# A selective-scan kernel: operations moved behind odd scans, a third working bank, a new schedule

## The chip, the cores and the metric

One Trainium2 chip, one of its cores. The metric is the device time of one launch in microseconds (us), the median of the runs shown; a profile is one further execution, recorded instruction by instruction. Engines: TensorE (PE, with its weight loads as PEld), VectorE (DVE), ScalarE (ACT), GpSimd (POOL), SyncE (SP, which here only issues transfers).

## The reference

Input x is 8 rows (a batch) of 1024 steps by 128 features, fp32. First half:

```
x = x + norm(gated_sum(mamba(norm(x)), mamba on the reversed steps))
mamba: LayerNorm, x @ W_in (two halves xp and z of 256), causal convolution of 4 taps,
  silu; xp @ W_xproj gives dt (64), B (16), C (16) per step;
  delta = softplus(dt @ W_dt + b_dt)
  h[d,n] = exp(delta[d] * A[d,n]) * h[d,n] + delta[d] * B[n] * xp[d]   (one step of the scan)
  y[d] = sum over n of C[n] * h[d,n] + D[d] * xp[d];  y * silu(z) @ W_out + residual
```

d runs over 256, n over 16, so each step of each direction updates 4096 states. Second half: a mixture of 8 experts, the best 2 for each of the 8192 tokens, with a norm behind each expert and one at the end. The change touches only the first half (the function `mamba` of the kernel).

## The kernel before

**Tiling.** A row and direction is cut in two chunks of 512 steps; the four of them (forward 0 and 1, backward 0 and 1) are the units u = 0 to 3 of a row. A unit's 4096 states are 32 groups of 128 partitions, and one group of one unit is a **slot**: 128 slots to a row, 1024 in all. The scan runs along the free axis (512 steps). Units 0 and 2 start from zero and save their last column for the second chunk; units 1 and 3 start from that column (`carry`).

**One slot.** ACT makes the decay exp(delta*A) into `da` (`decay`, L668). PE transposes the product u*B of that group into PSUM, `bb` (`turn_back`, L1082, four transposes). DVE scans, `hs <- da, bb` (`scan`, L887). After every second (odd) scan POOL multiplies both new groups by C in one instruction over 1024 columns (`two_groups`, L471), in units 0 and 2 behind a small copy of the last column (L467). PE sums four groups at a time over n into the PSUM tile `Y` (`reduce`, L1099). `hs` is a ring of HRING = 8 groups, so the scan of slot s waits until the reduction of slot s-8 is done; `bb` and `da` are rings of DEEP = 4.

**Once in a unit**, for a later unit: four taps times x (`product_x`, L1027), bias and tanh and silu, the product with W_xproj (`product_dbl`, L1045), B transposed (`turn_b`), the product with W_dt (`product_delta`), softplus on ACT with two table loads, `softplus_sum` (DVE, L855), `softplus_residue` (POOL, L444), `make_delta` (DVE, L860), `make_u` (POOL, L453), z (`product_z`, L1039), the transposition of u, and 64 products of u with B (`times_b`: 48 on ACT, L655; 16 on DVE, L871, 256 columns each). At the unit's end `gate_y` (L896) and the product with W_out (`product_out`) whose result ACT moves to `fbT` (`take_out`, L676). Once in a row: statistics, the gated sum (L904 to L910, with `sum_directions` on POOL, L479), the final norm (`normalise_sum`, L930, eight DVE instructions) and `make_x3` (L936).

**Order.** Nothing is scheduled at run time. Each engine runs a loop over slots, and a `step` says by hand what it issues in which slot: `unit(-36)` means "36 slots ahead of the unit's first", `whole(148)` "148 slots behind the row's first". All engines run this program in order and meet at semaphores. Most of the once-in-a-unit work uses the two PSUM banks of one tile `W`, which it hands on from user to user. PSUM is full: four banks `bb`, two `Y`, two `W`.

**DVE operations whose operands all lie in SBUF** are L871, L855, L860, L930 and L936. All others of DVE in the scan phase read PSUM, or are statistics with one input. L871 stands in the slots 0 to 3 of every eight, one in each; L860 in the slots 13 and 14 of a unit.

Of the kernel before, what the change touches and what calls it, by code (L numbers as in the profile page):

```python
# [29 lines left out]
P = 128  # L30
# [3 lines left out]
CH = 512  # L34
# [7 lines left out]
LAG = 4  # L42
# [30 lines left out]

def directed(ap, direction):
    return ap if direction == 0 else ap[:, ::-1]
# [24 lines left out]
FIRST, LAST = -72, 124  # L100
# [7 lines left out]
def mamba(nc, ctx, ident, cols, mhalf, x, ln_w, ln_b, W_in, b_in, conv_w, conv_b, W_xproj, W_dt,  # L108
# [32 lines left out]
    tok = sb("tok", [P, TILES, DM])  # L141
    x2T = sb("x2T", [P, STEPS + 2 * PAD])
# [33 lines left out]
    bb = pb("bb", [P, DEEP, CH])  # L176
# [29 lines left out]
    x2_turned = sig("x2_turned", 1)  # L206
    x2T_ready = sig("x2T_ready", 1)
# [45 lines left out]
    a4_turned = sig("a4_turned", 1)  # L253

    sum_copied = sig("sum_copied", 1)
# [44 lines left out]
    def _(sp):  # L300
# [74 lines left out]
        def step(b, s, before, after):  # L375
            unit, whole, slot = clock(b, s, before, after)
            for half in range(NH):
                if at := unit(-6 + 4 * half):
                    spread_delta(*at, half)
                if at := unit(-18 + half):  # L380
                    store_delta(*at, half)
# [7 lines left out]
            if (row := whole(190)) is not None:  # L389
                load_residual(row)  # L390
            if (row := whole(242)) is not None:
                store_x3(row)
            if (row := whole(250)) is not None:
                sp.wait_ge(x3_stored.sem, x3_stored.at(row, 16))
                sp.sem_inc(sp_ticks.sem, 1)
# [10 lines left out]
    def _(pool):  # L406
# [85 lines left out]
        def step(b, s, before, after):  # L492
            unit, whole, slot = clock(b, s, before, after)
            for half in range(NH):
                if at := unit(-21 + half):
                    softplus_residue(*at, half)
                if at := unit(-18 + 2 * half):
                    make_u(*at, half)
            for c in range(NCH):
                if (row := whole(147 + GROUPS * c)) is not None:  # L500
# [3 lines left out]
            if (row := whole(223)) is not None:  # L504
# [14 lines left out]
    def _(act):  # L519
# [8 lines left out]
        nc.scalar.activation(halfbg[:, :], cols[:, C_BG:C_BG + 1], ACT.Copy).then_inc(sum_copied.sem, 1)  # L528
        act.wait_ge(sum_copied.sem, 1)
# [20 lines left out]
        def evacuate_x2(b):  # L550
            act.wait_ge(x2_turned.sem, x2_turned.at(b, 1))
            act.wait_ge(z_mm.sem, z_mm.at(b, 0))
            nc.scalar.activation(x2T[:, PAD:PAD + STEPS], W[:, :, :].rearrange("p a t -> p (a t)"),
                                 ACT.Copy).then_inc(x2T_ready.sem, 1)
# [9 lines left out]
        def make_x2(b, tiles):  # L564
            if tiles[0] == 0:
                act.wait_ge(rstdA.sem, rstdA.at(b, 10))
                act.wait_ge(x3_ready.sem, x3_ready.at(b - 2, 0))
# [35 lines left out]
        def take_bt(b, u):  # L603
            act.wait_ge(bt_mm.sem, bt_mm.at(b, u + 1))
            act.wait_ge(b_made.sem, b_made.at(b, GROUPS * (u - 1)))
            nc.scalar.activation(BT[:, u % 2].rearrange("p t n -> p (t n)"), W[:, 1, 0:4 * NS], ACT.Copy) \
# [28 lines left out]
        def softplus_ln(b, u):  # L635

            act.wait_ge(u_ready.sem, u_ready.at(b, NH * u))
# [33 lines left out]
        def take_out(b, u):  # L671
# [4 lines left out]
            nc.scalar.activation(fbT[:, d, CH * c:CH * c + CH], W[:, 1, :], ACT.Identity,  # L676
                                 bias=cols[:, C_BOUT + d:C_BOUT + d + 1]).then_inc(fb_ready.sem, 1)

        def gate(b, c):
# [3 lines left out]
            nc.scalar.activation(tg[:, :], W[:, 0, :], ACT.Tanh, bias=halfbg[:, 0:1], scale=0.5) \  # L683
                .then_inc(tg_ready.sem, 1)

        def take_sum(b, next_row):
            act.wait_ge(a4_turned.sem, a4_turned.at(b, 1))
            if next_row:
                act.wait_ge(x2_turned.sem, x2_turned.at(b + 2, 1))
            else:  # L690
                act.wait_ge(x3_ready.sem, x3_ready.at(b, 0))
            nc.scalar.activation(tok[:, :, :].rearrange("p t d -> p (t d)"), W[:, :, :].rearrange("p a t -> p (a t)"),
                                 ACT.Copy).then_inc(sum_copied.sem, 1)

        def step(b, s, before, after):
# [9 lines left out]
            if at := unit(-37):  # L705
                conv(*at, 0)
            if at := unit(-35):
                tanh_x(*at, 0)
            if at := unit(-34):
                conv(*at, 1)  # L710
            if at := unit(-32):
                tanh_x(*at, 1)
            if at := unit(-29):
                take_dbl(*at)
            if at := unit(-27):
                take_bt(*at)
                absolute(*at, 0)
            if at := unit(-26):
                rectified(*at, 0)
            if at := unit(-25):  # L720
                absolute(*at, 1)
                rectified(*at, 1)
# [6 lines left out]
            if at := unit(-22):  # L729
                softplus_back(*at)  # L730
                gate_z(*at, 0)
            if at := unit(43):
                take_out(*at)
            if at := unit(-21):
                nc.scalar.preload_act_table_set("exp_and_others")
            if at := unit(-19):
                gate_z(*at, 1)
            if at := unit(-18):
                tanh_z(*at)
            if at := unit(-15):  # L740
                take_u(*at, 0)
            if at := unit(-13):
                take_u(*at, 1)
# [5 lines left out]
            for c in range(NCH):  # L749
                if (row := whole(150 + GROUPS * c)) is not None:  # L750
                    gate(row, c)
            if (row := whole(-43)) is not None:
                evacuate_x2(row)
            if (row := whole(215)) is not None:
                take_sum(row, after)

        for s in range(FIRST, -40):
            step(0, s, False, True)
        act.wait_ge(made["prep_dve"].sem, PREP_DVE)
        for s in range(-40, SLOTS):  # L760
# [10 lines left out]
    def _(dve):  # L771
# [103 lines left out]
        def scan(b, s):  # L875
# [3 lines left out]
            if u % 2 == 1:  # L879
                at = d * GROUPS + g  # L880
                if g % 2 == 0:
# [6 lines left out]
                                         directed(bb[:, s % DEEP, :], d), initial, ALU.mult, ALU.add) \  # L888
# [10 lines left out]
        def gated_sum(b, c):  # L899

            V = W[:, 1, :]
            dve.wait_ge(value_mm.sem, value_mm.at(b, c + 1))
            dve.wait_ge(sfb_ready.sem, sfb_ready.at(b, c + 1))
            nc.vector.scalar_tensor_tensor(V, V, cols[:, C_BV:C_BV + 1], sfb[:, :], ALU.add, ALU.subtract) \  # L904
# [3 lines left out]
            nc.vector.scalar_tensor_tensor(V, tg[:, :], 1.0, V, ALU.add, ALU.mult).then_inc(gated_ready.sem, 1)  # L908
            dve.wait_ge(gated_ready.sem, gated_ready.at(b, c + 1))
            nc.vector.scalar_tensor_tensor(a4[:, CH * c:CH * c + CH], sfb[:, :], 2.0, V, ALU.mult, ALU.add) \  # L910
# [1040 lines left out]
```

## Time and profile before

| | us |
|---|---|
| median of 3 runs | 2789.18 (2783.96 to 2791.08) |
| profiled execution, its time | 2794.86 |
| its span, first to last instruction | 2793.1 |
| first scan starts | 73.49 |
| last scan ends | about 2172 |
| one row of four units in the middle | 266.2 |

The scan phase is about 2099 us of it, eight rows of 128 slots; the rest is the set-up, and the experts behind it. Busy time is that in which an engine executes; DVE records of neighbours overlap by about 0.08 us, so a DVE instruction of 0.32 us delays the next by 0.24.

### The profile page before, as it was taken

The numbers are of one execution on the slowest core, as the hardware profiler recorded it, in microseconds if no ns is written. First come the engines' busy times: TensorE is split into PE (matmuls) and PEld (weight loads), VectorE is DVE, ScalarE is ACT, GpSimd is POOL, SyncE is SP. The second block draws the span as 40 slices with busy tenths as digits, with TensorE's granted clock in tenths as the row PEclk, the third lists the DMA queues.
The fourth block names the chain that finished last, engine by engine and source line by source line (L and its number), as shares of the span: only waits on it lengthen the run. The fifth ranks groups of instructions, "written<-read, shape, count | busy, mean of one in ns | idle before, by whom it ended". The sixth has DMA issues, their size and how long they took to land. (4 is left out here: it accounts for less than half of the span.)

```text
span 2793.1 us, 41175 instructions
## 1 busy us (share of the span) xinstructions
PE 2040.5 (73%) x10777; PEld 1215.8 (44%) x10777; DVE 2213.1 (79%) x3360; ACT 2071.8 (74%) x4136; POOL 1876.1 (67%) x1436
## 2 busy tenths in 40 slices
PE   4777787778777877887787778777877524999930
PEld 2433443344344433443344444343444323999920
DVE  3888898989898989898988898888899554555753
ACT  4988898889888988888798889888987111566621
POOL 1677677767776776777677767766777355654776
PEclk8888999888998998899889989988897655999965
DMA  7322222222222222232222222222222335777832
GB/s 247 79 59 54 54 65 62 54 62 69 62 57 63 62 61 65 64 75 66 65 65 62 54 62 62 64 54 61 58 66 56 94 119 187 245 250 238 272 97 64
DMA packets 157573, 256.74 MB, mean 92 GB/s; under 512 B 24348, under 2 KB 66520, under 8 KB 157016
## 3 DMA queue, kind: packets, MB, share of 16 engines
q1 hardware_dynamic: 148888, 225.11, 29.1%
q0 software_dynamic: 8192, 16.79, 2.1%
q10 hardware_dynamic: 256, 12.06, 1.3%
q8 instruction: 101, 1.65, 0.3%
q14 instruction: 136, 1.11, 0.1%
HBM read 199.33 MB, written 66.60 MB: 95 GB/s over the span
## 5 line engine op out<-in xcount | busy, mean ns | idle before, releaser
L471 POOL TENSOR_TENSOR hs<-hs,Crep 128x1024 f32<-128x1024 f32 x512 | 1216.3, 2379 | 240.4 <-DVE hs L887 214.6
L1082 PEld LDWEIGHTS bb<-ident,uB 128*128 128x128 f32 x4096 | 521.5, 154 | 675.1 <-issue 379.6
L668 ACT ACTIVATE da<-Drep,negA 128x512 f32<-128x512 f32 x1024 | 731.4, 714 | 108.2 <-DVE hs L887 101.6
L1082 PE MATMUL bb<-ident,uB 128*128 128x128 f32 x4096 | 694.7, 303 | 109.5 <-DVE hs L887 97.2
L887 DVE TENSOR_TENSOR_SCAN hs<-da,bb 128x512 f32<-128x512 f32 x512 | 610.0, 1207 | 134.2 <-PE Y L1099 90.9
L887 DVE TENSOR_TENSOR_SCAN hs<-da,carry,bb 128x512 f32<-128x512 f32 x512 | 641.2, 1267 | 83.4 <-PE Y L1099 65.7
L655 ACT ACTIVATE uB<-uT,BT 128x256 f32<-128x256 f32 x1536 | 688.1, 497 | 0.0
L871 DVE TENSOR_SCALAR uB<-uT,BT 128x256 f32<-128x256 f32 x512 | 356.5, 697 | 3.1 <-ACT uT L645 3.1
L1099 PE MATMUL Y<-hs,red 128*32 128x512 f32 x2048 | 309.3, 660 | 12.2 <-POOL hs L471 11.8
L1027 PE MATMUL W<-x2T,Wk 128*128 128x512 f32 x512 | 259.2, 612 | 5.7 <-DVE Wk L828 5.0
L1039 PE MATMUL W<-x2T,Wz 128*128 128x512 f32 x128 | 98.2, 861 | 173.9 <-ACT fbT L676 173.9
L444 POOL TENSOR_TENSOR w1p<-ex,w1p 128x512 f32<-128x512 f32 x64 | 95.8, 1497 | 183.5 <-ACT w1p L633 183.5
L1898 PEld LDWEIGHTS Ob<-wbuf,hT 128*128 128x128 f32 x1472 | 192.0, 191 | 16.1 <-ACT hT L1576 0.2
L1898 PE MATMUL Ob<-wbuf,hT 128*128 128x128 f32 x1472 | 193.4, 274 | 0.0
L467 POOL COPY carry<-hs 128x2 f32<-128x2 f32 x256 | 47.6, 186 | 208.2 <-DVE hs L887 208.1
L1888 PE MATMUL Hb<-xhi,w1s 128*128 128x512 f32 x368 | 160.8, 438 | 0.0
L1478 POOL DMA_INDIRECT xg_scratch<-xln,slot x128 | 128.5, 1004 | 43.4 <-issue 36.0
L1045 PE MATMUL W<-xp,Wdbc 128*96 128x512 f32 x128 | 90.7, 799 | 90.5 <-DVE xp L843 90.5
L1504 POOL DMA_INDIRECT ya<-yg_scratch,slot x128 | 128.9, 1007 | 36.9 <-issue 36.9
L1570 ACT ACTIVATE xhi<-Tx 128x512 fp32r<-128x512 f32 x46 | 27.5, 599 | 125.6 <-PE Tx L1874 122.8
L1757 DVE TENSOR_TENSOR Ob<-Ob,wbuf 128x512 f32<-128x512 f32 x46 | 32.1, 698 | 108.8 <-PE Ob L1898 108.8
L1576 ACT ACTIVATE hT<-Hb,wbuf 128x512 f32<-128x512 f32 x184 | 116.3, 683 | 0.0
(192 smaller groups left out, 2876.1 us busy)
## 6 DMA issues: line engine op xcount, KB each, us to landing
Drep<-delta_scratch SPq DMA_DIRECT2D x256, 256.0 KB, 4.6
Crep<-c_scratch SPq DMA_DIRECT2D x512, 64.0 KB, 2.1
w1s<-w1tab_scratch SPq DMA_DIRECT2D x46, 512.0 KB, 4.0
wbuf<-wtab_scratch SPq DMA_DIRECT2D x46, 450.0 KB, 4.7
delta_scratch<-lg SPq DMA_DIRECT2D x64, 256.0 KB, 2.0
xtile<-xg_scratch SPq DMA_DIRECT2D x46, 256.0 KB, 3.0
yg_scratch<-ytile SPq DMA_DIRECT2D x46, 256.0 KB, 2.3
xn<-in_L_attn_x SPq DMA_DIRECT2D x8, 512.0 KB, 6.9
```

The lines of the kernel that those rows point to most:

```text
L471: nc.gpsimd.tensor_tensor(h, h, Crep[:, r:r + 1, :].to_broadcast([P, 2, CH]), ALU.mult) \
L655: nc.scalar.activation(uB[:, r % 2, t, :, 32 * n:32 * n + 32], uT[:, u % 2, t, :].rearrange("p (g c) -> p g c", c=32), ACT.Copy, scale=BT[ ...
L668: nc.scalar.activation(da[:, s % DEEP, :], Drep[:, k, :], ACT.Exp, scale=negA[:, at:at + 1]) \
L871: nc.vector.tensor_scalar(uB[:, r % 2, t, :, 32 * n:32 * n + 32], uT[:, u % 2, t, :].rearrange("p (g c) -> p g c", c=32), BT[:, u % 2, t, ...
L887: nc.vector.tensor_tensor_scan(directed(hs[:, s % HRING, :], d), directed(da[:, s % DEEP, :], d), directed(bb[:, s % DEEP, :], d), initial ...
L1027: product = nc.tensor.matmul(W[:, half, :], Wk[:, d, k, P * half:P * half + P], x2T[:, at:at + CH], start=(k == 0), stop=(k == TAPS - 1))
L1082: last = nc.tensor.transpose(bb[:, s % DEEP, P * t:P * t + P], uB[:, r % 2, t, k, :], ident[:, :])
L1099: last = nc.tensor.matmul(Y[32 * q:32 * q + 32, half, :], red[:, :], hs[:, s % HRING, :], start=False, stop=(r == ROUNDS - 1), skip_group_ ...
L1478: nc.gpsimd.indirect_dma_start(out=xg[b], out_offset=bass.IndirectOffsetOnAxis(slot[:, b, k, t:t + 1], 0), in_=xln[:, b, t, :], in_offset= ...
L1504: nc.gpsimd.indirect_dma_start(out=ya[:, c % NF, k, j, :], out_offset=None, in_=yg[b], in_offset=bass.IndirectOffsetOnAxis(slot[:, b, k, t ...
L1888: last = nc.tensor.matmul(Hb[:, n % HB, :], w, xx[:, g % 2, :], start=(m == 0), stop=(m == 2))
L1898: last = nc.tensor.matmul(Ob[:, q, j, :], hT[:, n % HB, P * j:P * j + P], wbuf[:, k, E_W2 + DM * f:E_W2 + DM * f + DM], start=(f == 0 and ...
```

## The change

- `times_b` of DVE: instead of one instruction behind each of the scans 0, 1, 2, 3 of every eight slots, two behind scan 7 and two behind scan 1 (`-9 + 2i`, two products each), all odd.
- Other SBUF-only operations move to odd slots: `make_delta` from 13 and 14 to 13 and 15, `normalise_sum` from slots 4, 6, 8 and 10 of unit 3 to slots 9, 11, 13 and 15 of unit 2, two instructions in each, `make_x3` from slot 16 of unit 3 to slot 19 of unit 2. `softplus_sum` stays in slot 11.
- `bb` shrinks from four banks to three; the bank set free is a new tile `V`. `turn_x2`, `turn_b`, `product_out`, the gated sum and `turn_sum` use `V` in place of `W`; the transpositions of a whole row into two banks are now two halves into one. `turn_back` of a slot waits for the last scan that used its bank, as a rule three slots before; since 128 is no multiple of 3 a list `B_BUFFER` says which bank each slot has, with one irregular place at slots 41 to 43 of a row.
- `reduce` is issued one slot earlier (LAG 4 to 3) and ahead of the slot's `turn_back`, no longer behind it.
- The schedule of all engines is laid out anew: `product_x` in slots 22 to 25 of a unit, two taps each (before 24 to 26 and 28 to 30); `product_dbl` in 31 and 1 (before 0 and 2); `product_z` in 10 and 11 (before 9 and 12) and no longer waiting for `take_out`; `take_out` in 12 (before 11). The tail behind the last row takes 22 slots fewer (LAST 124 to 102). A new tile `ts` takes the gated sum, which no longer shares `tok`.

```diff
-LAG = 4
+LAG = 3
+SHIFT = GROUPS + 9
+B_BUFFER = [(s + SLOTS) % 3 if s < SHIFT else s % 3 for s in range(SLOTS)]
...
-    bb = pb("bb", [P, DEEP, CH])
+    bb = pb("bb", [P, 3, CH])
+    V = pb("V", [P, CH])
...
# ScalarE
-                    if at := unit(RSLOTS * r - 9 + i):
+                    if at := unit(RSLOTS * r - 10 + i):
...
# VectorE
-                for i in range(4):
-                    if at := unit(RSLOTS * r - 8 + i):
-                        for k in range(TD * i, TD * (i + 1)):
+                for i in range(2):
+                    if at := unit(RSLOTS * r - 9 + 2 * i):
+                        for k in range(2 * TD * i, 2 * TD * (i + 1)):
                             times_b(*at, r, k)
...
-                if at := unit(-19 + half):
+                if at := unit(-19 + 2 * half):
                     make_delta(*at, half)
...
-                if (row := whole(228 + 2 * k)) is not None:
+                if (row := whole(201 + 2 * k)) is not None:
                     normalise_sum(row, range(2 * k, 2 * k + 2))
...
-            if (row := whole(240)) is not None:
+            if (row := whole(211)) is not None:
                 make_x3(row)
...
# GpSimd
-                if at := unit(-18 + 2 * half):
+                if at := unit(-18 + 3 * half):
                     make_u(*at, half)
...
# TensorE
-            pe.wait_ge(h_ready.sem, h_ready.at(b, s - DEEP + 1))
+            own, before = b_buffer(s)
+            pe.wait_ge(h_ready.sem, h_ready.at(b, before + 1))
...
         def product_z(b, u, half):
-            if half == 1:
-                pe.wait_ge(fb_ready.sem, fb_ready.at(b, u - 1))
...
         def step(b, s, before, after):
+            for m in range(RSLOTS):
+                if at := unit(LAG + 3 + 4 * m):
+                    reduce(at[0], RSLOTS * at[1] + m)
             if at := slot(-2):
                 turn_back(*at)
...
-            for m in range(RSLOTS):
-                if at := unit(LAG + 3 + 4 * m):
-                    reduce(at[0], RSLOTS * at[1] + m)
-                for i, ks in enumerate(((0,), (1, 2), (3,))):
-                    if at := unit(-40 + 4 * half + i):
-                        for k in ks:
-                            product_x(*at, half, k)
+                for i in range(2):
+                    if at := unit(-42 + 2 * half + i):
+                        product_x(*at, half, 2 * i)
+                        product_x(*at, half, 2 * i + 1)
```

## Rows read from the trace of the kernel before

**Rows 1.** The page's span and busy time of each engine.
```profile
span 2793.1 us, 41175 instructions
PE 2040.5 (73%) x10777; PEld 1215.8 (44%) x10777; DVE 2213.1 (79%) x3360; ACT 2071.8 (74%) x4136; POOL 1876.1 (67%) x1436
```

**Rows 2.** Busy time in the units 0 to 3 of the fourth row.
```profile
core 0: us, PE busy (x) PEld busy (x) DVE busy (x) ACT busy (x) POOL busy (x), PEclk, DMA share, GB/s
862.87:927.07 64.20, 52.78 (x262) 28.74 (x263) 56.00 (x62) 58.05 (x110) 45.91 (x36) 0.87 0.19 51
927.07:993.70 66.63, 52.92 (x262) 27.00 (x262) 58.53 (x78) 58.50 (x110) 49.13 (x33) 0.92 0.32 75
993.70:1061.87 68.17, 51.43 (x274) 27.63 (x272) 59.45 (x74) 59.33 (x111) 48.11 (x38) 0.92 0.25 61
1061.87:1129.08 67.21, 50.27 (x246) 25.97 (x246) 60.91 (x67) 54.24 (x100) 46.68 (x23) 0.85 0.25 64
sum 266.21, PE 207.40 PEld 109.34 DVE 234.89 ACT 230.12 POOL 189.83; mean PE 51.85 PEld 27.33 DVE 58.72 ACT 57.53 POOL 47.46
```

**Rows 3.** DVE's groups in that row: busy us, mean ns | idle before, releasers.
```profile
L887 DVE TENSOR_TENSOR_SCAN hs<-da,carry,bb 128x512 f32<-128x512 f32 x64 | 80.3, 1267 | 10.1 <-PE Y L1099 8.1 <-issue 2.0
L887 DVE TENSOR_TENSOR_SCAN hs<-da,bb 128x512 f32<-128x512 f32 x64 | 76.3, 1207 | 18.2 <-PE Y L1099 12.6 <-issue 4.5 <-PE bb L1082 1.1
L871 DVE TENSOR_SCALAR uB<-uT,BT 128x256 f32<-128x256 f32 x64 | 44.1, 689 | 0.0
L860 DVE TENSOR_TENSOR lg<-lg,w1p 128x512 f32<-128x512 f32 x8 | 14.7, 1840 | 0.0
L930 DVE TENSOR_SCALAR tok<-tok,mvG,rsG 128x128 f32<-128x128 f32 x8 | 2.9, 396 | 0.0
```

**Rows 4.** Waits of PE in that row, total us, times, longest.
```profile
PE W L1039 <- ACT fbT L676: 23.3, 4, 7.2
PE W L1045 <- DVE xp L843: 10.6, 3, 4.0
```

**Rows 5.** All engines in order of time, unit 1, behind the scans 9 and 10.
```profile
947.24 0.33 DVE L871 TENSOR_SCALAR uB<-uT,BT 128x256 f32<-128x256 f32 x1
947.40 2.40 POOL L471 TENSOR_TENSOR hs<-hs,Crep 128x1024 f32<-128x1024 f32 x1 [1.91 <-DVE hs L887]
...
948.67 1.28 DVE L871 TENSOR_SCALAR uB<-uT,BT 128x256 f32<-128x256 f32 x1
```

**Rows 6.** The same view in the second row, unit 3, behind scan 16.
```profile
566.65 2.37 POOL L471 TENSOR_TENSOR hs<-hs,Crep 128x1024 f32<-128x1024 f32 x1
...
568.80 0.38 DVE L871 TENSOR_SCALAR uB<-uT,BT 128x256 f32<-128x256 f32 x1
...
568.98 1.32 POOL L453 TENSOR_TENSOR u<-lg,xp 128x512 f32<-128x512 f32 x1
569.10 2.29 DVE L936 TENSOR_TENSOR x<-tok,x 128x1024 f32<-128x1024 f32 x1
```

**Rows 7.** The same view in the fourth row, unit 2, behind scan 19.
```profile
1041.04 0.32 DVE L871 TENSOR_SCALAR uB<-uT,BT 128x256 f32<-128x256 f32 x1
...
1041.29 0.19 POOL L467 COPY carry<-hs 128x2 f32<-128x2 f32 x1 [1.45 <-DVE hs L887]
1041.55 2.38 POOL L471 TENSOR_TENSOR hs<-hs,Crep 128x1024 f32<-128x1024 f32 x1
```

**Rows 8.** The same view in the fourth row, unit 3, behind scan 0.
```profile
1062.96 0.19 POOL L467 COPY carry<-hs 128x2 f32<-128x2 f32 x1
1063.06 0.32 DVE L871 TENSOR_SCALAR uB<-uT,BT 128x256 f32<-128x256 f32 x1
```

**Rows 9.** Busy time in a stretch of unit 0, slots 6 to 13.
```profile
876.00:893.00 17.00, 11.74 (x67) 6.25 (x66) 13.70 (x16) 16.67 (x27) 9.99 (x9) 0.95 0.06 16
```

**Rows 10.** PE's groups in the fourth row, as in rows 3.
```profile
L1082 PE MATMUL bb<-ident,uB 128*128 128x128 f32 x512 | 87.6, 304 | 12.9 <-DVE hs L887 12.6
L1027 PE MATMUL W<-x2T,Wk 128*128 128x512 f32 x64 | 32.1, 604 | 0.1
```

**Rows 11.** The end of the last row, in order of time.
```profile
2183.05 1.98 PE L1137 MATMUL W<-fbT,Wgs 128*128 128x512 f32 x4 [0.78 <-ACT fbT L676]
...
2184.88 1.88 PE L1137 MATMUL W<-fbT,Wvs 128*128 128x512 f32 x4
2185.08 0.69 ACT L683 ACTIVATE tg<-W,halfbg 128x512 f32<-128x512 f32 x1 [2.08 <-PE W L1137]
2186.80 0.76 DVE L904 SCALAR_TENSOR_TENSOR W<-W,cols,sfb 128x512 f32<-128x512 f32 x1 [9.55 <-PE W L1137]
```

More of the change, by code:

```diff
@@ L71, in unit_of, with b_buffer @@
     return (0, u) if u < NCH else (1, 2 * NCH - 1 - u)
+SHIFT = GROUPS + 9
+B_BUFFER = [(s + SLOTS) % 3 if s < SHIFT else s % 3 for s in range(SLOTS)]
+def b_buffer(s):
+    own = B_BUFFER[s]
+    return own, max(e for e in range(s - 6, s) if B_BUFFER[e % SLOTS] == own)
 def directed(ap, direction):
@@ L99 @@
 RSLOTS = GROUPS // ROUNDS
-FIRST, LAST = -72, 124
+FIRST, LAST = -72, 102
 TD = 1
@@ L503, in step @@
                 rstds_in(row)
-            if (row := whole(223)) is not None:
+            if (row := whole(197)) is not None:
                 rstds_gated(row)
@@ L749, in step @@
             for c in range(NCH):
-                if (row := whole(150 + GROUPS * c)) is not None:
+                if (row := whole(144 + GROUPS * c)) is not None:
                     gate(row, c)
[L752 to L757, printed above, removed]
+                if (row := whole(-48 + 4 * c)) is not None:
+                    evacuate_x2(row, c)
+                if (row := whole(186 + 4 * c)) is not None:
+                    take_sum(row, c)
+            if (row := whole(228)) is not None:
+                act.wait_ge(x3_ready.sem, x3_ready.at(row, 1))
+        for s in range(FIRST, -42):
             step(0, s, False, True)
         act.wait_ge(made["prep_dve"].sem, PREP_DVE)
-        for s in range(-40, SLOTS):
+        for s in range(-42, SLOTS):
             step(0, s, False, True)
@@ L958, in step @@
                 softplus_sum(*at)
-            if at := unit(-17):
+            if at := unit(-16):
                 silu_z(*at)
             for c in range(NCH):
-                if (row := whole(151 + GROUPS * c)) is not None:
+                if (row := whole(149 + GROUPS * c)) is not None:
                     gated_sum(row, c)
@@ L1183, in step @@
                 for k in range(2):
-                    if (row := whole(148 + GROUPS * c + k)) is not None:
+                    if (row := whole(143 + GROUPS * c + 4 * k)) is not None:
                         products_gated(row, c, k, inside)
-            if (row := whole(-44)) is not None:
-                turn_x2(row)
-            if (row := whole(214)) is not None:
-                turn_sum(row, inside, after)
+                if (row := whole(-49 + 4 * c)) is not None:
+                    turn_x2(row, c)
+                if (row := whole(185 + 4 * c)) is not None:
+                    turn_sum(row, c)
         pe.wait_ge(made["prep_dve"].sem, 4)
-        for s in range(FIRST, -40):
+        for s in range(FIRST, -42):
             step(0, s, False, True)
@@ L1195, in _ @@
         pe.wait_ge(made["half_made"].sem, 10)
-        for s in range(-40, SLOTS):
+        for s in range(-42, SLOTS):
             step(0, s, False, True)
```

228 lines of the change are left out of this document (104 added, 124 removed).

## The prediction, on record before the result was seen

> **What bounds the kernel now.** I read the page's busy times first. No engine is full: VectorE 79% of the span, ScalarE and TensorE 74 and 73% [rows 1]. But the change touches only the scan phase, so I took one middle row there, unit by unit. DVE is busy for 234.9 of 266.2 us, ACT for 230.1, PE for 207.4, POOL for 189.8 [rows 2]. DVE sets the pace, with 31.3 us of idle time in the row, and ACT stands only 5 us behind it: whatever DVE saves, a unit can't fall below ACT's 57.5 us on average (66.6 now). So the gain has a floor of about 9 us a unit, and a loss has none.
>
> DVE's idle time is seen in its groups: 20.7 us of it ends with the reduction `Y` of L1099, which is 8.1 in units with carry and 12.6 in those without [rows 3]. Why the reduction is late is seen in PE's waits: PE stands 23.3 us in `product_z` for `take_out`, and 10.6 in `product_dbl` for the silu, with the reduction queued behind both [rows 4].
>
> DVE's busy time holds a second loss. L871 works on 256 columns; alone it takes 0.32 or 0.33 us, but its mean is 0.689, and L860 has a mean of 1.840 [rows 3]. The time order shows why. Behind scan 9 the instruction starts at 947.24, POOL's L471 only 0.16 later, and DVE needs 0.33. Behind scan 10 it starts at 948.67, while L471 (947.40 + 2.40 = 949.80) still runs: it takes 1.28 and ends at 949.95, that is 0.15 behind POOL [rows 5]. So an SBUF-only operation of DVE that finds POOL in a large instruction stands still until that one is done. Scans read PSUM and do not.
>
> **The change, part by part.** All in us per row; DVE durations less the 0.08 by which neighbours overlap.
>
> *The first of a pair* costs 0.24, as now behind odd scans [rows 5].
>
> *The second of a pair* is the question. It starts at +0.24. In units 0 and 2 POOL has its copy first: the copy starts at +0.25, L471 at +0.51 [rows 7]. The second is through by then: 0.24, and the pair 0.49. In units 1 and 3 there is no copy, and L471 starts at +0.16 [rows 5], ahead of the second. What happens when POOL arrives during one DVE operation and another stands right behind is seen with `make_x3`: L871 at 568.80, POOL's L453 at 568.98, L936 at 569.10. L936 takes 2.29 us and ends at 571.39; L453 ended at 570.30 [rows 6]. POOL got in between, though the DVE instructions stand back to back, and L936 did its 1.09 us afterwards. So I take it that the second waits for all of L471: 0.16 + 2.40 + 0.15 - 0.08 = 2.63 for the pair. The two bounds of a pair in units 1 and 3 are 0.49 and 2.63; the row that has the same order of starts is the upper one, so I take 2.63.
>
> Units 0 and 2: 16 pairs x 0.49 = 7.8. Units 1 and 3: 16 x 2.63 = 42.1. Less 2.1 for slot 25 of unit 1, where POOL has the small instructions of the row's statistics ahead of L471; plus about 3, estimated, for slot 15, where POOL comes with a queue (two residues, two u) and both of the pair may wait. Together 50.8, against 44.1 - 64 x 0.08 = 39.0 now [rows 3]: **+11.8**.
>
> *make_delta.* 14.7 now for eight [rows 3]. The first stays in slot 13. The second moves into slot 15 behind the pair, and meets the next of POOL's queue, except in unit 2. About the same: 0 (bounds: 8 x 0.59 = 4.7, a gain of 9; 8 x 2.5, a loss of 6).
>
> *Norm and make_x3.* Eight instructions, 2.9 now, and 2.29 for L936 [rows 3, 6]. `make_x3` alone behind scan 19 costs 1.15: -1.1. The eight of the norm now stand in slots 9, 11, 13, 15 behind pairs or `make_delta`; there is a fourth or fifth SBUF operation in a slot, and L471 is waiting from +0.51 on. Three of eight wait for about 2.4: +7. Together **+6**.
>
> *The reduction earlier, product_z without take_out, product_dbl a slot earlier* take away what makes the 20.7 us of waits for `Y`. What is late next is ACT: in slots 6 to 13 it is busy for 16.67 of 17.00 us [rows 9], and none of that work is removed (two table loads, softplus). Units 0 and 2 therefore keep idle time on DVE: its work there is about 53 and 61, ACT's 58.05 and 59.33 [rows 2], and with some 3 us for handing over between engines unit 0 comes to 61.5 and unit 2 to 65.5. In units 1 and 3 DVE has about 70 and 69 and waits little, 1.5 each. Idle: 8.5 + 1.5 + 4.5 + 1.5 = 16, against 31.3: **-15**.
>
> *Three banks.* `turn_back` may now run ahead by three scans in place of four. A slot's four transpositions take 87.6 / 128 = 0.7 of PE, the scan 1.2, so they are ready in time where PE has nothing else. In slots 22 to 25 it has two taps a slot, 32.1 / 16 = 2.0 with the transpositions 2.7 [rows 10]: 10.8 us against some 5.5 of DVE's in units 0 and 2. The lead of two scans and the 3 us above cover part of it; I add nothing (bound: 4.5 per such unit, below). The irregular place at slot 41 leaves the lead at one scan once a row, under 1 us.
>
> *V, SP, POOL.* The moved stores of delta and of x3, the load of the residual and `make_u` one slot later are due many slots ahead; SP is not behind any of the row's larger waits. Nothing. *The tail*: with one bank `product_value` waits for the tanh, where both products now run behind each other (2183.05 and 2184.88, tanh at 2185.08) [rows 11]: about 0.9 twice, and 0.4 for the halves of the last turn: +2 once.
>
> **Sum.** DVE 234.9 + 11.8 + 0 + 6 = 252.7; with 16 idle 268.7, against 266.2: +2.5 per row, +20 for eight, +2 for the tail: 22. The profiled execution took 2794.9, so 2817; that stood 5.7 above the median of the runs, so the median should be 2811.
>
> **A rule weighed.** POOL's copy L467 also reads SBUF. It runs from 1062.96 to 1063.15, L871 starts at 1063.06 inside it and takes 0.32, as if alone [rows 8]. The Trainium skill ("SBUF — State Buffer", "Who interferes with whom") has whichever of the two engines issues first hold the shared port pair for its whole instruction and the other fully block. By that rule the second of a pair in units 0 and 2, which starts together with the copy, would wait for it too. The row speaks against it for so small an instruction. That is a rival below, priced from the copy's 0.19.
>
> **The rivals.**
>
> 1. *DVE keeps the port between two operations that stand back to back.* For it: nothing in rows; against it, rows 6. Then a pair costs 0.49 everywhere: 2.14 less for 16 pairs, of which four (slots 7 and 9) lie in ACT's stretch and one was free: 23.5, and some 5 of the norm and delta. Row 240, but ACT's floor with 3 us of handing over is 4 x 60.5 = 242: -26.7 per row, 2811 - 214 = 2597. It decides as soon as the medians of L871 in units 1 and 3 stand at 0.33.
>
> 2. *The second waits, but the idle time goes almost entirely*, as ACT uses the long stops of units 1 and 3 to run ahead into the next unit. For it: only ACT's wait for `Y` and PE held it back; against it: `da` is a ring of four slots, so ACT can't be further ahead. Idle 6 in place of 16: -10 x 8, 2731. The kernel is faster as soon as the idle time per row falls under 13.5 (266.2 - 252.7); this is the rival on the other side with the most weight.
>
> 3. *The three banks and the one V make PE late*: 4.5 in units 0 and 2 each (above), 9 x 8 = 72: 2883. For it: 10.8 us of PE in four slots; against it: banks stand filled ahead elsewhere, DVE waits for `bb` are 1.1 us now [rows 3].
>
> 4. *Small POOL instructions block as well*: 16 seconds wait some 0.15: 2.4 x 8 = 19: 2830.
>
> 5. *Gain and loss cancel*, within 0.3% of 2789 (2781 to 2798), which is also what a measurement of this kernel can't tell from no change.
>
> **Chances.** Forecast (2798 to 2860) 0.45; rival 1 0.12; rival 2 0.18; rival 3 0.10; rival 4 0.05; rival 5 0.10. Faster: 0.12 + 0.18 = 0.30, and 0.02 for a smaller delta wait: 0.32. Same 0.10. Slower 0.58. The range reaches from rival 2 to rival 3, 2731 to 2883, and leaves out rival 1; the forecast's own is 2798 to 2860.
>
> **What the profile after would show.** L871 with two kinds only, 0.32 and about 2.4, the second kind in units 1 and 3 alone, busy sum per row near 51 + 5; units 1 and 3 near 70 us, units 0 and 2 near 62 and 65; the waits of DVE for `Y` below 5 us per row; PE's 23.3 in `product_z` gone; ACT waiting on DVE's scans in units 1 and 3. Wrong if the second of a pair is as quick as the first, or if DVE's idle time per row falls under 13.5 us, or if `bb` becomes a wait of more than 5.

## The result and the profile after

The change makes the kernel slower. Median 2867.09 us (2865.43 to 2877.90, four runs) against 2790.13 (2783.96 to 2798.30, four runs): ratio 1.0286, 95% interval 1.0269 to 1.0303, +77 us. The forecast was 2811, +21, with 2798 to 2860 around it; the result lies 7 above that range. The profiled execution took 2866.38, that is 71.5 more than the one before.

The page of the changed kernel, its span and busy times, as in [rows 1]:

```profile
span 2864.6 us, 41228 instructions
PE 2094.5 (73%) x10777; PEld 1215.4 (42%) x10777; DVE 2325.9 (81%) x3360; ACT 2079.8 (73%) x4152; POOL 1880.3 (66%) x1436
```

DVE gained 112.8 us of busy time with the same 3360 instructions; the other engines gained 54 (PE), 8 and 4. The first scan starts at 75.29 and the last ends at about 2244, so the scan phase takes some 2169 against 2099: +70, nearly 9 a row. The tail behind it is unchanged (621). All that matters is inside the rows.

The fourth row by units, busy time of each engine as in [rows 2]:

```profile
889.95:954.39 64.44, 55.34 (x263) 29.14 (x264) 53.48 (x63) 56.56 (x107) 45.47 (x36) 0.87 0.17 47
954.39:1026.34 71.95, 55.21 (x267) 28.92 (x266) 68.06 (x77) 60.30 (x113) 49.79 (x32) 0.91 0.33 78
1026.34:1095.51 69.17, 53.48 (x265) 26.39 (x264) 62.07 (x84) 57.69 (x108) 49.40 (x38) 0.88 0.21 56
1095.51:1164.75 69.24, 50.58 (x251) 24.72 (x249) 66.69 (x57) 56.16 (x104) 45.70 (x21) 0.93 0.26 61
sum 274.80, PE 214.60 PEld 109.17 DVE 250.30 ACT 230.72 POOL 190.36; mean PE 53.65 PEld 27.29 DVE 62.58 ACT 57.68 POOL 47.59
```

The row is 8.6 longer: DVE is busy for 15.4 more (250.3 against 234.9) and idle for 6.8 less (24.5 against 31.3). Units 1 and 3 have little idle time left (3.9 and 2.6); units 0 and 2 have 11.0 and 7.1.

Which instructions grew, and what ends the waits, is seen in DVE's groups of the same row, as in [rows 3]:

```profile
L889 DVE TENSOR_TENSOR_SCAN hs<-da,carry,bb 128x512 f32<-128x512 f32 x64 | 78.7, 1261 | 5.0 <-issue 4.2 <-ACT da L680 0.8
L889 DVE TENSOR_TENSOR_SCAN hs<-da,bb 128x512 f32<-128x512 f32 x64 | 75.6, 1205 | 10.6 <-issue 7.1 <-PE bb L1084 3.3
L873 DVE TENSOR_SCALAR uB<-uT,BT 128x256 f32<-128x256 f32 x65 | 56.8, 913 | 0.0
L862 DVE TENSOR_TENSOR lg<-lg,w1p 128x512 f32<-128x512 f32 x8 | 11.9, 1492 | 0.0
L931 DVE TENSOR_SCALAR ts<-ts,mvG,rsG 128x128 f32<-128x128 f32 x8 | 9.5, 1232 | 0.0
L857 DVE TENSOR_TENSOR lg<-lg,rl 128x1024 f32<-128x1024 f32 x4 | 4.9, 1226 | 4.2 <-ACT lg L652 4.2
```

L873 is the `times_b` of before (L871): 56.8 for 65 against 44.1 for 64. The norm costs 9.5 for the same eight instructions that took 2.9. `make_delta` fell from 14.7 to 11.9. No wait ends with the reduction `Y` any more, where 20.7 did.

The same windows for L873 alone (us, DVE busy and count, clock, DMA share, GB/s) split its sum by unit:

```profile
889.95:954.39 64.44, 7.51 (x17) 0.87 0.17 47
954.39:1026.34 71.95, 19.24 (x17) 0.91 0.33 78
1026.34:1095.51 69.17, 6.55 (x17) 0.88 0.21 56
1095.51:1164.75 69.24, 21.07 (x17) 0.93 0.26 61
```

The sixteen instructions of a unit (the seventeenth reaches over a window's edge) cost about 7 us in units 0 and 2 and about 20 in units 1 and 3. Before, they cost 11.18, 8.62, 14.03 and 10.26 in the units 0 to 3: the change made them cheaper in units 0 and 2 and twice as dear in units 1 and 3. Why, is seen in the order of time. Unit 1 behind scan 7, DVE and POOL lines (start, us, engine, line; "x2" joins two instructions that stand back to back):

```profile
965.32 2.42 DVE L889 TENSOR_TENSOR_SCAN hs<-da,carry,bb 128x512 f32<-128x512 f32 x2
...
965.48 4.73 POOL L483 TENSOR_TENSOR hs<-hs,Crep 128x1024 f32<-128x1024 f32 x2 [0.57 <-DVE hs L889]
...
967.67 2.70 DVE L873 TENSOR_SCALAR uB<-uT,BT 128x256 f32<-128x256 f32 x2
...
970.29 1.27 DVE L889 TENSOR_TENSOR_SCAN hs<-da,carry,bb 128x512 f32<-128x512 f32 x1
```

The second of each two by itself, from narrower windows:

```profile
967.82 2.39 POOL L483 TENSOR_TENSOR hs<-hs,Crep 128x1024 f32<-128x1024 f32 x1
...
967.91 2.46 DVE L873 TENSOR_SCALAR uB<-uT,BT 128x256 f32<-128x256 f32 x1
```

The pair holds DVE from 967.67 to the next scan at 970.29: 2.62. POOL's second L483 starts at 967.82, behind the first of the pair and ahead of the second (967.91). It ends at 965.48 + 4.73 = 970.21, and the pair ends at 970.37, 0.16 behind it. In this row 15 of the 16 pairs of units 1 and 3 have such a long second; the one in slot 25 of unit 1 has not. A pair of unit 0, behind scan 9:

```profile
905.57 0.59 DVE L873 TENSOR_SCALAR uB<-uT,BT 128x256 f32<-128x256 f32 x2
...
905.82 0.19 POOL L479 COPY carry<-hs 128x2 f32<-128x2 f32 x1 [0.47 <-DVE hs L889]
906.08 1.21 DVE L889 TENSOR_TENSOR_SCAN hs<-da,bb 128x512 f32<-128x512 f32 x1
906.09 2.37 POOL L483 TENSOR_TENSOR hs<-hs,Crep 128x1024 f32<-128x1024 f32 x1
```

Here POOL has its small copy first, L483 comes 0.52 behind the pair's start, and both are through: 0.51.

Most of the idle time that stays lies in units 0 and 2, and the longest waits come right behind this place. DVE alone, unit 0, scans 11 to 13 (in brackets the idle time before and what ended it), then ACT alone in the same stretch:

```profile
909.65 1.22 DVE L889 TENSOR_TENSOR_SCAN hs<-da,bb 128x512 f32<-128x512 f32 x1 [2.36 <-issue]
912.56 1.23 DVE L857 TENSOR_TENSOR lg<-lg,rl 128x1024 f32<-128x1024 f32 x1 [1.69 <-ACT lg L652]
913.70 1.21 DVE L889 TENSOR_TENSOR_SCAN hs<-da,bb 128x512 f32<-128x512 f32 x1
917.01 1.22 DVE L889 TENSOR_TENSOR_SCAN hs<-da,bb 128x512 f32<-128x512 f32 x1 [2.09 <-issue]
```

```profile
906.60 1.28 ACT L727 ACT_TABLE_LOAD   x1
907.89 1.06 ACT L635 ACTIVATE ex<-ex 128x1024 f32<-128x1024 f32 x1
908.86 0.70 ACT L680 ACTIVATE da<-Drep,negA 128x512 f32<-128x512 f32 x1
...
914.90 1.28 ACT L734 ACT_TABLE_LOAD   x1
916.20 0.72 ACT L680 ACTIVATE da<-Drep,negA 128x512 f32<-128x512 f32 x1
```

The decay of 908.86 ends at 909.56 and the scan starts at 909.65; the decay of 916.20 ends at 916.92 and the scan starts at 917.01. These waits stand as "issue", but what DVE waits for is ACT's decay, behind a table load and softplus. All six waits by `issue` of this row end 0.09 behind the end of the decay that the scan needs, and every unit has one of 2.1 to 2.4 before scan 13. From scan 9 to scan 14 of this unit ACT has no free time (one window, columns as in [rows 2]):

```profile
904.43:919.34 14.91, 10.56 (x56) 5.31 (x56) 8.77 (x10) 14.85 (x23) 7.71 (x7) 1.00 0.06 19
```

ACT 14.85 of 14.91, DVE 8.77. In the row as a whole, DVE waits 15.5 us by `issue` and for `lg` (11.3 and 4.2), 3.3 for `bb`, 3.3 for ACT's part of `W`, 1.2 for `V`, 0.8 for `da`.

### The profile page after: what moved, and what is told of

Its sections match the earlier page's. It is cut to its first block and busy times, and to the rows that moved or that the text cites. A ratio compares the mean times of both kernels' runs of the same rounds, so it can differ in the third digit from the quotient of the medians.

```text
span 2864.6 us, 41228 instructions
## 1 busy us (share of the span) xinstructions
PE 2094.5 (73%) x10777; PEld 1215.4 (42%) x10777; DVE 2325.9 (81%) x3360; ACT 2079.8 (73%) x4152; POOL 1880.3 (66%) x1436
## 5 line engine op out<-in xcount | busy, mean ns | idle before, releaser
L483 POOL TENSOR_TENSOR hs<-hs,Crep 128x1024 f32<-128x1024 f32 x512 | 1218.9, 2384 | 272.1 <-DVE hs L889 249.8
L1084 PEld LDWEIGHTS bb<-ident,uB 128*128 128x128 f32 x4096 | 504.1, 153 | 929.1 <-DVE hs L889 654.8
L667 ACT ACTIVATE uB<-uT,BT 128x256 f32<-128x256 f32 x1536 | 689.9, 499 | 22.6 <-PE bb L1084 22.0
L889 DVE TENSOR_TENSOR_SCAN hs<-da,bb 128x512 f32<-128x512 f32 x512 | 603.7, 1204 | 89.3 <-issue 48.6
L889 DVE TENSOR_TENSOR_SCAN hs<-da,carry,bb 128x512 f32<-128x512 f32 x512 | 628.6, 1261 | 40.1 <-issue 32.5
L1101 PE MATMUL Y<-hs,red 128*32 128x512 f32 x2048 | 387.4, 689 | 76.8 <-POOL hs L483 76.7
L873 DVE TENSOR_SCALAR uB<-uT,BT 128x256 f32<-128x256 f32 x512 | 433.0, 886 | 3.1 <-ACT uT L657 3.1
L1025 PE MATMUL W<-x2T,Wk 128*128 128x512 f32 x512 | 243.4, 600 | 5.3 <-DVE Wk L830 5.3
L479 POOL COPY carry<-hs 128x2 f32<-128x2 f32 x256 | 64.3, 251 | 180.1 <-DVE hs L889 178.2
L1101 PEld LDWEIGHTS Y<-hs,red 128*32 128x32 f32 x2048 | 52.1, 113 | 236.8 <-POOL hs L483 168.9
L1025 PEld LDWEIGHTS W<-x2T,Wk 128*128 128x128 f32 x512 | 89.0, 193 | 71.9 <-issue 66.2
```

Source lines behind the costliest of these rows:

```text
L483: nc.gpsimd.tensor_tensor(h, h, Crep[:, r:r + 1, :].to_broadcast([P, 2, CH]), ALU.mult) \
L667: nc.scalar.activation(uB[:, r % 2, t, :, 32 * n:32 * n + 32], uT[:, u % 2, t, :].rearrange("p (g c) -> p g c", c=32), ACT.Copy, scale=BT[ ...
L873: nc.vector.tensor_scalar(uB[:, r % 2, t, :, 32 * n:32 * n + 32], uT[:, u % 2, t, :].rearrange("p (g c) -> p g c", c=32), BT[:, u % 2, t, ...
L889: nc.vector.tensor_tensor_scan(directed(hs[:, s % HRING, :], d), directed(da[:, s % DEEP, :], d), directed(bb[:, b_buffer(s)[0], :], d), i ...
L1025: product = nc.tensor.matmul(W[:, half, :], Wk[:, d, k, P * half:P * half + P], x2T[:, at:at + CH], start=(k == 0), stop=(k == TAPS - 1))
L1084: last = nc.tensor.transpose(bb[:, own, P * t:P * t + P], uB[:, r % 2, t, k, :], ident[:, :])
```

## The experiments

Ratios are to the kernel before on the same chip, with 95% intervals. Differences of two ratios are taken where kernels ran on different chips. "Row" is the fourth row. Where an edit changes more than one thing, the text says so.

**1. A small copy ahead of L483 in units 1 and 3 of the changed kernel.** Its target is read by nobody; nothing of the computation is left out.

```diff
                 pool.wait_ge(carry_saved.sem, carry_saved.at(b, at // 2 + 1))
+            else:
+                nc.gpsimd.tensor_copy(spare[:, at:at + 2], h[:, :, 0]).then_inc(spare_made.sem, 1)
+                pool.wait_ge(spare_made.sem, spare_made.at(b, at // 2 + 1))
```

> The changed kernel; in units 1 and 3 POOL now also makes a small copy of two columns (to a spare tile that nobody reads) ahead of each large multiplication, as it does in units 0 and 2. No work of VectorE changes. Theory (port: POOL's multiplication starts 0.16 us behind the first of a pair and ahead of the second): the multiplication then starts at about +0.5, the second of each pair needs 0.24 instead of about 2.4, VectorE's L873 falls from 54 us per row to about 18, a row from 275 to 245-255, the kernel from 2867 to 2640-2700, though POOL has 32 copies more per row. Rival (the time was lost to three banks and one V, pairs only stand where VectorE waits anyway): the time stays within 1% of the changed kernel's, or grows by the copies.

Measured: 2769.20, ratio 0.9913 (0.9897 to 0.9930), 98 less than the changed kernel. In order of time, unit 1 behind scan 3, DVE and POOL lines:

```profile
926.96 0.71 DVE L880 TENSOR_SCALAR uB<-uT,BT 128x256 f32<-128x256 f32 x2
...
927.21 0.24 POOL L486 COPY spare<-hs 128x2 f32<-128x2 f32 x1
927.53 2.35 POOL L490 TENSOR_TENSOR hs<-hs,Crep 128x1024 f32<-128x1024 f32 x1
```

and the group of the row:

```profile
L880 DVE TENSOR_SCALAR uB<-uT,BT 128x256 f32<-128x256 f32 x64 | 29.1, 494 | 0.0
```

Extra work on POOL makes the pair quick (0.71 in place of 2.70), because the large instruction starts 0.57 behind the pair's start and not 0.16. So the second of a pair waits for POOL's large instruction. The time missed both expectations, 69 us above the range of the first. It fell by less than DVE's work: busy time fell 25.8 a row (250.3 to 224.5), the row 10.1 (to 264.67). The rest came back as idle time, 40.2 against 24.5: waits for `bb` alone, which PE fills, rose from 3.3 to 13.7.

**2. One `times_b` behind each odd scan, on the changed kernel.**

```diff
-                for i in range(2):
+                for i in range(4):
                     if at := unit(RSLOTS * r - 9 + 2 * i):
-                        for k in range(2 * TD * i, 2 * TD * (i + 1)):
+                        for k in range(TD * i, TD * (i + 1)):
                             times_b(*at, r, k)
```

> The changed kernel; times_b of VectorE is one instruction behind each of four odd scans (7, 1, 3, 5 of every eight slots) instead of two behind 7 and two behind 1. Theory (port): every one of the 64 per row needs 0.24, since POOL's multiplication starts 0.16 behind it; L873 at about 20 us per row of busy time, a row at 245-255, the kernel at 2640-2700. Rival (it is the order of the queues, not the second instruction of a pair): turn_back of slot 8r now waits for the instruction behind scan 8r-3, PE's lead shrinks further, and the time stays over 2830.

Measured: 2764.72, ratio 0.9904 (0.9885 to 0.9923): -102. The same as the copy by another way, and again above the expected range, by 65 us. Row 266.86, DVE busy 226.15, idle 40.7.

**3. The pairs alone, on the kernel before.** `-8 + i` becomes the pairs of the change, all else stays.

> The kernel before; only times_b of VectorE moved, to two behind the odd scans 7 and 1 of every eight slots. Theory: L871 goes from 44 to about 55 us per row, so a row grows by 5 to 11 us and the kernel to 2830-2880. Rival (the pairs cost nothing by themselves, the new schedule did): within 1% of 2790, or faster, as even slots are no longer used.

Measured: 2862.61, ratio 1.0255 (1.0238 to 1.0272): +71, beside the change's +77, and within what was expected. Its units 1 and 3 and its row, columns as in [rows 2]:

```profile
949.05:1023.90 74.85, 56.14 (x264) 29.11 (x263) 70.29 (x77) 58.04 (x108) 49.79 (x32) 0.86 0.32 71
...
1087.10:1160.65 73.55, 53.05 (x248) 28.36 (x246) 70.93 (x68) 55.32 (x102) 47.79 (x23) 0.84 0.24 62
sum 274.29, PE 209.56 PEld 112.41 DVE 247.14 ACT 229.59 POOL 190.56; mean PE 52.39 PEld 28.10 DVE 61.78 ACT 57.40 POOL 47.64
```

DVE's busy time rose by 12.2 and the row by 8.1: units 1 and 3 are 14.6 longer together, units 0 and 2 are 6.5 shorter (62.69 and 63.20, [rows 2] for before). 15.1 us of waits for `Y` stay here. The change removes those, and yet its row is as long.

**4. Three banks alone, on the kernel before** (`B_BUFFER`, `b_buffer` and the wait of `turn_back`; the fourth bank lies unused).

> The kernel before with three banks of bb instead of four (the bank set free stays empty), with the same list of banks as the changed kernel has; nothing else. Forecast's price for the third bank was nothing, with a bound of 9 us per row. Theory A (ring not the limit): within 0.5% of 2790. Theory B (PE's lead and with it ACT's lead shrink by one scan, and VectorE's idle time of 24.5 us per row after the change comes from there): 4 to 10 us per row, 2820 to 2870.

Measured: 2777.43, ratio 0.9947 (0.9926 to 0.9967). Three banks cost nothing here; the kernel is even half a per cent faster, at the edge of what the first expectation allowed, and that isn't explained.

**5. One `times_b` behind each odd scan, on the kernel before.** The edit of experiment 2, from `-8 + i`.

> The kernel before; only times_b of VectorE moved, one instruction behind each of the odd scans 7, 1, 3, 5 of every eight slots. Theory (the place of the instruction is all that matters, the rest of the new schedule is worth little): near the changed kernel with the same edit, 2765, so 2730 to 2780. Rival (the new schedule, V and the earlier reduction pay once the pairs are gone): 2785 or more here, so that the rest of the change is worth 20 us or more.

Measured: 2687.44, ratio 0.9616 (0.9600 to 0.9632), -106: the fastest of all, and 43 us below the range of the nearer expectation. The sums of its fourth row:

```profile
sum 252.50, PE 198.77 PEld 105.36 DVE 224.27 ACT 229.44 POOL 191.19; mean PE 49.69 PEld 26.34 DVE 56.07 ACT 57.36 POOL 47.80
```

ACT is now busier than DVE. Against [rows 2] DVE is busy for 10.6 less and the row is 13.7 shorter: here the saving comes through in full, and idle time falls a little (28.2).

**6. One more ScalarE instruction of 1.04 us per unit, in slot 9, on the changed kernel.** Its target is read by nobody.

```diff
             nc.scalar.activation(lg[:, :, :], ex[:, :, :], ACT.Ln, bias=ones[:, 0:1]).then_inc(ln_ready.sem, 1)
+            nc.scalar.activation(spare[:, :, :], ex[:, :, :], ACT.Identity, bias=ones[:, 0:1]).then_inc(spare_made.sem, 1)
```

> The changed kernel with one more ScalarE instruction of 1.04 us per unit in slot 9 (ex plus one into a spare tile that nobody reads), 32 in all. Theory (the idle time of VectorE that the forecast took off, and that stayed, is waiting for ScalarE in slots 9 to 14, where ScalarE is full): each unit grows by about 1, the kernel by 25 to 35, to 2890 to 2902. Rival (VectorE's idle time there comes from the port, the ring of bb or GpSimd's queue, and ScalarE only fills it): under 10 us more.

Measured: 2894.93, ratio 1.0356 (1.0325 to 1.0387): 27.8 above the changed kernel by the medians and 0.0070 by the ratios, which is 19.5, for 32 x 1.04 = 33.3 us of work: 0.6 to 0.8 us per us. The intervals of the two ratios lie 0.0022 apart at the least, so the kernel did become slower, but the size is rough. Its row:

```profile
sum 279.31, PE 213.95 PEld 108.24 DVE 250.16 ACT 235.74 POOL 190.13; mean PE 53.49 PEld 27.06 DVE 62.54 ACT 58.93 POOL 47.53
```

DVE's busy time is unchanged; all of the 4.5 us is idle time of DVE (29.2 against 24.5). So ScalarE's work there is on the path for the most part, although the page has it busy for 73% of the span only.

**7. ScalarE's `times_b` back to their slot** (`-10 + i` to `-9 + i`), on the changed kernel, to see whether that shift keeps ACT behind.

> The changed kernel with ScalarE's times_b back at 9 slots ahead instead of 10 (as before). At -10 its first instruction needs turn_back of slot 8r-9, which PE can do only after scan 8r-12, so ScalarE has a lead of two slots at most when the full stretch begins; at -9 it has three. Theory A (this lead is what keeps VectorE idle in slots 11 and 13): 10 to 40 us less, 2827 to 2857. Theory B (ScalarE's amount of work in the stretch, not its lead, sets it): within 0.3% of 2867, as the same work then ends a slot later.

Measured: 2890.65, ratio 1.0342 (1.0317 to 1.0367), 16 us more than the changed kernel by the ratios, 24 by the medians. Neither theory had it: later is worse, so the shift isn't what keeps ACT late. Waits by `issue` and for `lg` are 16.4 a row, where they were 15.5.

**8. The reduction as before: one slot later and behind `turn_back`**, on the changed kernel.

```diff
-LAG = 3
+LAG = 4
...
-            for m in range(RSLOTS):
-                if at := unit(LAG + 3 + 4 * m):
-                    reduce(at[0], RSLOTS * at[1] + m)
             if at := slot(-2):
                 turn_back(*at)
+            for m in range(RSLOTS):
+                if at := unit(LAG + 3 + 4 * m):
+                    reduce(at[0], RSLOTS * at[1] + m)
```

> The changed kernel with the reduction issued a slot later and behind turn_back, as before (LAG 4). The forecast ascribed 20.7 us per row of waits for Y to its place and to what stood ahead of it on PE. Theory A (the place of the reduction took them away): they come back, 5 to 15 us per row, 2900 to 2980. Theory B (what took them away is that product_z and product_dbl no longer hold PE up): under 10 us in all, within 0.3% of 2867.

Measured: 2982.25, ratio 1.0673 (1.0655 to 1.0691): +115, at the upper end of what was expected if its place matters. Waits of DVE in its row (us in total, times, longest):

```profile
DVE hs L889 <- PE Y L1101: 17.4, 18, 1.9
DVE hs L889 <- issue: 10.5, 7, 2.4
DVE lg L857 <- ACT lg L652: 4.7, 4, 1.7
```

The waits for `Y` are back with 17.4, and the 15.2 for ACT stay. In this schedule the place of the reduction (its slot and its order ahead of `turn_back`, moved together here) is what removed the waits for `Y`.

**9. The norm with one instruction behind each odd scan** from 17 to 31 of unit 2, `make_x3` in slot 2 of unit 3, its store, load and their waits moved along, on experiment 2.

```diff
-                if (row := whole(201 + 2 * k)) is not None:
-                    normalise_sum(row, range(2 * k, 2 * k + 2))
...
+            for k in range(TILES):
+                if (row := whole(209 + 2 * k)) is not None:
+                    normalise_sum(row, range(k, k + 1))
```

> The changed kernel with single times_b behind odd scans (as a_single, 2765) and with the eight norm instructions one in each odd slot 17 to 31 of unit 2, away from the slots 9 to 15, and make_x3 in slot 2 of unit 3 (what stores it follows). In a_single unit 2 is 7.6 us longer than in the kernel before with single times_b, and all of it stands in the slots 9, 13 and 15. Theory (the pairs of norm instructions behind other operations wait for the port one by one): unit 2 falls by 5 to 8, the kernel to 2700 to 2730. Rival (unit 2 is long for ScalarE's stretch, the norm only fills it): 2755 to 2770.

Measured: 2753.63, ratio 0.9880 (0.9849 to 0.9911). That is 11 below experiment 2 (0.9885 to 0.9923), but the intervals overlap, so a gain isn't shown; the 2700 to 2730 of the first expectation did not come. In the profiled executions, as a mean over the rows 2 to 7, unit 2 fell from 69.8 to 64.4, as was expected, but unit 3, which now has the last of the norm and `make_x3`, rose from 62.4 to 65.9. So 3.5 of the 5.4 us stood again one unit later.

**10 to 12. Parts of the change's plan for TensorE, on experiment 5.** LAG 3 with the reduction first; then three banks, with `V` for `product_out` and `take_out` only and `product_z` no longer waiting; then both.

> The kernel before with single times_b behind odd scans (b_single, 2687), and the reduction a slot earlier and ahead of turn_back, as in the change. VectorE still waits some 2 us before scan 4 and 1.3 before scan 8 of every unit there. Theory A (the earlier reduction takes these away): 1 to 3 us per unit, 2590 to 2655. Theory B (they are PE standing in product_dbl and product_z, which the reduction can't pass): within 0.5% of 2687.

> b_single (2687) with three banks of bb, and V used by product_out and take_out alone; product_z no longer waits for take_out. PE stood 23 us per row there before the change. Theory (that wait held up the reduction and turn_u behind it): 0.5 to 1.5 us per unit, 2640 to 2675. Rival (PE's wait was covered, and the missing fourth bank costs with a faster VectorE): 2680 or more.

> Both edits of bs_v and bs_lag3 on b_single: single times_b, three banks, V for product_out, reduction earlier and first. If both gains are real and stand behind each other: 2560 to 2640, the fastest so far. Rival (ScalarE's stretch of slots 5 to 14 is left, and takes back what the reduction gives): 2640 to 2690.

Measured: 2706.68, ratio 0.9700 (0.9668 to 0.9732); 2733.24, 0.9796 (0.9773 to 0.9818); 2716.41, 0.9735 (0.9711 to 0.9759): 19, 46 and 29 us above experiment 5 by the medians, 23, 50 and 33 by the ratios. Each makes the fastest version slower. Of the six expectations only the rival of the second (2680 or more) holds. The waits of the first, in its row, show the pattern:

```profile
DVE hs L887 <- ACT da L668: 10.4, 5, 3.3
DVE hs L887 <- PE bb L1082: 8.1, 9, 1.7
DVE hs L887 <- issue: 7.5, 6, 2.1
DVE lg L855 <- ACT lg L640: 4.7, 4, 1.4
```

Experiment 5 has 13.1 for `Y` and 3.2 for `bb` in that view. The waits for `Y` are gone in the first, and ones for ACT and for `bb` have come in their place. ACT also comes later to its table load there, seen from DVE: as a mean over the rows 2 to 7 it started 0.13, 0.09 and 0.87 behind scan 9 in the units 0, 1 and 2 of experiment 5, and starts 2.02, 1.94 and 3.29 behind it here. In the second the waits for `Y` doubled to 26.4. Whether its cost comes from the three banks or from `V` was not separated; in experiment 4, with a slower DVE, three banks were free.

## Why the prediction missed its size

**Right: the pair.** 2.63 was taken for units 1 and 3 and 0.49 for units 0 and 2, from the order of starts in [rows 5 to 7]; the trace has 2.62 and 0.51. L873 has its long kind in units 1 and 3 (about 20 us each, against 7). Experiments 1, 2 and 3 show it by adding, by removing and alone. The Trainium skill ("SBUF — State Buffer", "Who interferes with whom") says of VectorE in its 2-port modes and GpSimd that whichever issues first keeps the shared ports until its instruction is over. For the second of a pair and the large instruction the traces here agree: it ends 0.16 behind POOL. For the small copy they do not: the pair of unit 0 took 0.59 with the copy starting inside it, so a wait of the order of the copy's 0.19 is not seen.

**Right within 2.4: the busy side.** DVE busy 252.7 forecast, 250.3 measured. `times_b` +12.7 in recorded busy time (+11.8 forecast, overlap taken off); norm and `make_x3` some 6 (+6 forecast: 9.5 + 1.4 against 2.9 + 2.29, +5.7); `make_delta` -2.8, where 0 was taken between bounds of -9 and +6. That it came out lower hid part of what the idle term missed.

**Wrong: the idle term**, "Idle: 8.5 + 1.5 + 4.5 + 1.5 = 16, against 31.3: -15". Measured 11.0 + 3.9 + 7.1 + 2.6 = 24.5, so -6.8. It was 1.1 to 2.6 us too small in every unit. That is 8.5 per row, less the 2.4 by which the busy side was high: 6.1, or 49 of the 56 us missed; most of the other 7 is that the medians stand 77 apart and the profiled executions 71.5. The mechanism behind the term was named rightly: ACT's full stretch is what is late next. Its price was wrong. For units 0 and 2 the working compared DVE's and ACT's sums over a whole unit and added "some 3 us for handing over", a number with no row behind it; for unit 2 this gives 59.33 + 3 = 62.3 and not the 65.5 that was taken, so that term doesn't follow from its own working. The stretch itself should have been costed: between scans 9 and 14 ACT is at 14.85 of 14.91, and DVE, with 8.77 of work there, can't bring its later work forward to fill the 6.1 that are left, since each scan needs its decay. The trace before had it already, for the same scans of its fourth row:

```profile
882.23:895.13 12.90, 7.49 (x40) 4.13 (x38) 11.15 (x12) 12.86 (x19) 7.02 (x6) 0.85 0.08 22
```

ACT was at 12.86 of 12.90 there. DVE was busy for 11.15 of them, in part by standing behind POOL (the `times_b` behind scan 10 took 1.67 there), which costs little where a later scan of the stretch waits for ACT anyway (1.33 before scan 13).

A second thing was not in the working: how early ACT comes to that stretch. Before, in order of time:

```profile
880.85 1.22 DVE L887 TENSOR_TENSOR_SCAN hs<-da,bb 128x512 f32<-128x512 f32 x1 [1.71 <-PE Y L1099]
...
882.15 1.28 ACT L724 ACT_TABLE_LOAD   x1
882.23 1.21 DVE L887 TENSOR_TENSOR_SCAN hs<-da,bb 128x512 f32<-128x512 f32 x1
```

Scan 8 (880.85) stood 1.71 us for `Y`, and ACT's table load began 0.08 ahead of scan 9 (882.23). In the changed kernel it begins at 906.60, 2.17 behind scan 9 (904.43). As a mean over the rows 2 to 7 it was -0.07, -0.13, +0.69 and -1.71 us behind scan 9 in the four units, and is +2.16, +1.14, +1.54 and +1.54. The reading that fits is an exchange: the waits for `Y` ahead of scan 9 had given ACT its lead, and without them DVE is sooner at the stretch and waits inside it. Experiment 10 has the same where the earlier reduction is the only edit. Experiment 8 brings the waits for `Y` back, and there the table load stands at +1.10, +0.89, +1.71 and +0.90, so only part of the lead returns; no run moved ACT's lead by itself in the right direction.

As a mean over the rows 2 to 7, the time from scan 5 to scan 15 was 21.7, 23.6, 25.5 and 23.2 in the four units before and is 22.0, 22.6, 26.3 and 23.2 now: the stretch that ACT fills did not get shorter. For units 1 and 3 the 1.5 left no room for it, though softplus stands there too: the waits before scan 13 alone are 2.12 and 2.13 there. Experiment 6 shows that this work is on the path (0.6 to 0.8 us per us of it).

So what the schedule removed and what it bought differ. It took away the 20.7 us of waits for `Y`, as forecast, and PE's 23.3 in `product_z`. The waits of DVE that end with ACT rose from 9.4 us (6.5 by `issue` in the scans [rows 3], 2.0 for `lg`, 0.9 for two others) to 19.6 (11.3 by `issue`, 4.2 for `lg`, 3.3 for `W`, 0.8 for `da`), and those for PE's `bb` and `V` from 1.1 to 4.5. Experiment 8 shows that the reduction's place did remove the waits for `Y`, and experiment 3 that the new schedule as a whole bought nothing: with pairs the old schedule takes 2862.6, the new one 2867.1. With single operations the old one takes 2687.4 and the new one 2764.7, 77 more.

**The rivals.** 1, DVE keeps the port between two operations, fell (2.62). Its time would have been missed as well: experiment 1 has its cheap pairs and comes to 2769, not 2597, since 15.7 of the 25.8 us turn into idle time. 2, idle time goes almost entirely, fell with 24.5 against 6. 3, three banks make PE late: on the kernel before they don't (experiment 4), and waits for `bb` are 3.3 in the changed kernel, below the 5 that were set; with the quicker DVE of experiments 1 and 2 they are 13.7 and 16.0. So late PE is one of the things that a faster DVE meets in this schedule; whether three banks cause it there was not tried. 4, small POOL instructions block, fell. 5 fell.

**The signs named ahead.** The waits for `Y` and PE's 23.3 are gone as forecast, L873 has its two kinds with three long ones outside units 1 and 3, and units 1 and 3 stand at 71.95 and 69.24, near the 70. Units 0 and 2 do not: 64.44 and 69.17 against some 62 and 65. ACT waiting for DVE's scans tells nothing: 13.2 us in the row, but 12.3 before.

**What stays open.** Which parts of the new plan make up the 77 us that it costs with single operations. The norm in unit 2 may be one (unit 2 fell by 5.4 us a row in experiment 9, but a gain in all isn't clear of noise). The reduction's place (+19) and the banks with `V` (+46) each cost something on experiment 5, but don't add up (+29 together), and the crowding of `product_x` into slots 22 to 25 wasn't tried alone, nor was less work for ACT in its full stretch.

## What to carry to other kernels

Where DVE and POOL share work in SBUF, put one SBUF-only operation of DVE directly behind the scan that releases POOL's large instruction, and no second one unless a small POOL instruction stands ahead of the large one: the second pays for all of it (2.1 us here, 15 times a row). One behind each odd scan, in place of the old places, is worth 3.8% (experiment 5). Before idle time is credited to a schedule, take the stretch in which the next engine is full, slot by slot, and not the sums of a whole unit; the wait that was removed here was largely replaced by that engine's. And a wait that a view calls "issue" is to be held against the ends of all inputs: here they were all ACT's decay.

## What was not expected of the hardware

- A large GpSimd instruction that starts 0.15 to 0.16 us behind the first of two DVE instructions standing back to back is done ahead of the second, as in 15 of 16 pairs of units 1 and 3 of the row (pair 2.62); a copy of 0.24 us put ahead of it on GpSimd costs less than it saves, and the kernel is 98 us shorter for it.
- That small copy (128x2, SBUF to SBUF) starts inside the pair in experiment 1 and in unit 0 of the changed kernel, and the pair still takes 0.71 and 0.59 in place of 2.70.
- The operation that waited ends 0.15 to 0.16 behind GpSimd's ([rows 5], and 970.37 against 970.21): less than the 0.32 that such an instruction takes alone. Nothing here shows how the 0.15 comes about.
